# Last 42 feed-forward rows in one matmul group, w2 tails on two row halves, and three rotating weight buffers

**Profiler page.** The page is one execution under the profiler, slowest core; times in us unless marked ns, Lnnn a source line. Parts: engine busy times, 40 slices in busy tenths (PEclk is TensorE's granted clock), DMA queues, the critical chain, the costliest instruction groups (busy, mean ns, idle before and its releaser), DMA issues.

```text
span 2220.3 us, 30970 instructions; the slowest of 8 cores (2213.7 to 2220.3 us)
## 1 busy us (share of the span) xinstructions
PE 1958.1 (88%) x10248; PEld 785.0 (35%) x10248; DVE 939.5 (42%) x1373; ACT 992.3 (45%) x1307; POOL 677.6 (31%) x765
## 2 busy tenths in 40 slices
PE   5899999989877777799999999788878999999994
PEld 3233333323322222344444444233223443444341
DVE  3555555545566666434112211345662431133113
ACT  0666666765466756443111111466664331222122
POOL 3344443331376656300000001475661010001101
PEclk9999999989988898899999999899999999999997
DMA  8041010120421010244444445300003465456842
GB/s 125 15 124 20 11 20 10 39 39 10 105 76 58 1 58 1 48 67 76 79 67 77 77 79 102 65 17 11 20 1 50 74 109 106 71 108 125 129 72 89
DMA packets 42874, 134.96 MB, mean 61 GB/s; under 512 B 5856, under 2 KB 10080, under 8 KB 40928
## 3 DMA queue, kind: packets, MB, share of 16 engines
q0 software_dynamic: 28496, 98.68, 27.0%
q1 hardware_dynamic: 14224, 34.30, 4.7%
HBM read 206.46 MB, written 16.78 MB: 101 GB/s over the span
## 4 chain that ended last, share of the span: by engine, by line
PE 73%; DVE 7%; issue 7%; DMA 5%; ACT 5%; POOL 2%; DVEq 0%; ACTq 0%; POOLq 0%; SPq 0%
PE PS L853 14%; PE PS L839 13%; PE PS L840 13%; PE PS L748 5%; PE PS L705 5%; PE PS L647 4%; PE PS L683 3%; PE PS L653 2%; PE PS L767 2%; DMA POOL<-w1P 2%; PE PS L754 2%; PE PS L813 2%; PE PS L660 1%; DVE PS L1037 1%; DMA HF<-xT 1%
## 5 line engine op out<-in xcount | busy, mean ns | idle before, releaser
L839 PE MATMUL PS<-HF,POOL 128*128 128x512 bf16 (+1 forms) x1408 | 534.6, 380 | 14.0 <-DMA POOL<-w1P 9.8
L840 PE MATMUL PS<-HF,POOL 128*128 128x512 bf16 (+1 forms) x1408 | 533.9, 379 | 0.0
L853 PE MATMUL PS<-POOL 128*128 128x512 bf16 (+1 forms) x1408 | 319.2, 381 | 3.9 <-DMA POOL<-w2P 3.7
L1181 DVE SCALAR_TENSOR_TENSOR POOL<-PS,SMALL,POOL 128x512 bf16<-128x512 f32 (+1 forms) x176 | 132.1, 751 | 449.2 <-ACT POOL L1416 449.0
L1416 ACT ACTIVATE POOL<-PS,SMALL 128x512 f32<-128x512 f32 (+1 forms) x176 | 121.2, 689 | 430.5 <-PE PS L840 430.4
L1243 ACT ACTIVATE SQT<-PS,DS 128x1024 bf16<-128x1024 f32 (+1 forms) x231 | 251.9, 1122 | 92.8 <-DVE PS L935 51.3
L1651 POOL DMA_DIRECT2D POOL<-w1P x88 | 46.9, 533 | 592.3 <-PE PS L840 555.6
L839 PEld LDWEIGHTS PS<-HF,POOL 128*128 128x128 bf16 (+1 forms) x1408 | 136.7, 97 | 188.4 <-issue 22.9
L853 PEld LDWEIGHTS PS<-POOL 128*128 128x128 bf16 (+1 forms) x1408 | 132.6, 98 | 191.3 <-issue 48.8
L840 PEld LDWEIGHTS PS<-HF,POOL 128*128 128x128 bf16 (+1 forms) x1408 | 137.4, 98 | 165.7 <-issue 1.2
L1619 POOL TENSOR_TENSOR SQT<-SQT,SMB 128x256 bf16<-128x256 bf16 (+1 forms) x144 | 143.7, 1000 | 126.1 <-ACT SQT L1291 125.8
(11 more groups left out here) (161 smaller groups left out, 2611.1 us busy)
## 6 DMA issues: line engine op xcount, KB each, us to landing
POOL<-w1P POOLq DMA_DIRECT2D x88, 512.0 KB, 5.1
POOL<-w2P POOLq DMA_DIRECT2D x32, 704.0 KB, 6.4
XT<-xT SPq DMA_DIRECT2D x4, 2048.0 KB, 11.7
POOL<-CSH SPq DMA_DIRECT2D x16, 512.0 KB, 3.7
x1spill<-XT SPq DMA_DIRECT2D x4, 2048.0 KB, 9.7
XT<-x1spill POOLq DMA_DIRECT2D x16, 512.0 KB, 10.4
outT<-XT SPq DMA_DIRECT2D x8, 1024.0 KB, 4.7
POOL<-wqkD POOLq DMA_DIRECT2D x8, 512.0 KB, 5.2
```

Source lines behind the costliest of these rows:

```text
L839: e.matmul(a[0:aw], w[:, c, 0, 0:aw], rhs, start=c == 0, stop=c == 7)
L840: mm = e.matmul(g[0:aw], w[:, c, 1, 0:aw], rhs, start=c == 0, stop=c == 7)
L853: mm = e.matmul(y, w[0:kw, kk, :], k.MC[0:kw, kk, 512 * half:512 * half + 512], start=kk == 0, stop=kk == NK - 1)
L1181: e.scalar_tensor_tensor(k.MC[0:aw, kk, 512 * half:512 * half + 512], ffn_bank(k, th, i, 0)[0:aw], lnp(k, l, "b1a")[0:aw, kk:kk + 1], gelu ...
```

**Old kernel.**

| what | value |
|---|---|
| time, median of 3 runs | 2220.1 us (2217.98 to 2225.07) |
| profiled execution, its own time | 2221.86 us |
| its span on the slowest core | 2220.3 us |
| TensorE matmul busy | 1958.1 us, 88% |
| VectorE / ScalarE / GpSimd busy | 42% / 45% / 31% |
| L839 and L840 (w1), count and mean | 1408 each, 380 and 379 ns |
| L853 (w2), count and mean | 1408, 381 ns |
| TensorE idle before L839 for w1 loads | 9.8 us |
| TensorE idle before L853 for w2 loads | 3.7 us |
| w1 load: size, issue to landing | 512 KB, 5.1 us |
| w2 load: size, issue to landing | 704 KB, 6.4 us |
| granted TensorE clock, mean over the core | 0.957 |

**Task.**

```python
HID = int(DIM * 4 * 2 / 3)          # 2730, DIM = 1024
...
h = (h - mu) / jnp.sqrt(var + 1e-05) * lg + lb
h = h @ w1 + b1                     # w1: 1024 x 5460
a, g = jnp.split(h, 2, axis=-1)     # linear rows and gate rows
h = a * jax.nn.gelu(g, approximate=False)
x = x + h @ w2 + b2                 # w2: 2730 x 1024
```

**Patch.** The last 42 linear rows and the last 42 gate rows are packed as columns 0 to 41 and 64 to 105 of one weight tile, so that eight matmuls make both, in one bank. The product of this group is stored at partitions 0 to 41 for the first half of the tokens and at 64 to 105 for the second, and the last 42 rows of w2 are present at both places. The matmuls over these rows are held back to the end of the second half's group, where the two stand next to each other. The weights rotate over three buffers of 6144 bytes a partition, through both layers' w1 and w2 loads in one order; the third lies where two weight tiles of the local attention are, whose loads for layer 1 now wait for the feed-forward's use of it.

```diff
+            gate, lo = (1, 0) if awk == 128 else (0, 64)
+            w1p[k, :, :, gate, lo:lo + awk] = wg_[...]
...
+        w2p[2688 + 64:2730 + 64] = w2[l, 2688:2730]
...
-def w1_view(k, kk):
-    lo = 3072 * (kk % 2)
-    return k.WBQ[:, lo:lo + 2048].rearrange("p (c x j) -> p c x j", c=8, x=2)
...
+def ffn_weights(k, pos):
+    return k.POOL[:, 53248 + 6144 * (pos % 3):59392 + 6144 * (pos % 3)].bitcast(BF16)
+
+def ffn_used(k, l, pos):
+    th, i = divmod(pos, 30)
+    return k.s.w1.at(l, th, 2 * i + 1) if i < NK else k.s.w2.at(l, th, 2 * (i - NK) + 1)
+
+def tail_rows(half):
+    return slice(64 * half, 64 * half + 42)
...
# tensor_ffn
-                e.matmul(a[0:aw], w[:, c, 0, 0:aw], rhs, start=c == 0, stop=c == 7)
-                mm = e.matmul(g[0:aw], w[:, c, 1, 0:aw], rhs, start=c == 0, stop=c == 7)
+                if kk == NK - 1:
+                    mm = e.matmul(a[0:64 + aw], w[:, c, 0, 0:64 + aw], rhs, start=c == 0, stop=c == 7)
+                else:
+                    e.matmul(a, w[:, c, 0, :], rhs, start=c == 0, stop=c == 7)
+                    mm = e.matmul(g, w[:, c, 1, :], rhs, start=c == 0, stop=c == 7)
...
-            for kk in range(NK):
-                kw = w1_width(kk)
-                mm = e.matmul(y, w[0:kw, kk, :], k.MC[0:kw, kk, 512 * half:512 * half + 512],
-                              start=kk == 0, stop=kk == NK - 1)
-            mm.then_inc(*k.s.w2.tick(l, th, n))
+            for kk in range(NK - 1):
+                e.matmul(ffn_bank(k, th, 2 * NK + n, 0), w[:, kk, :],
+                         k.MC[:, kk, 512 * half:512 * half + 512], start=kk == 0, stop=False)
+            if half == 1:
+                if n == 1:
+                    e.wait_ge(*k.s.mtt.at(l, th, 2 * NK - 1))
+                for m in (n - 1, n):
+                    rows = tail_rows(m % 2)
+                    e.matmul(ffn_bank(k, th, 2 * NK + m, 0), w[rows, NK - 1, :],
+                             k.MC[rows, NK - 1, 512 * (m % 2):512 * (m % 2) + 512], start=False,
+                             stop=True).then_inc(*k.s.w2.tick(l, th, m))
...
# gpsimd_local, before the loads of tiles 2 and 3 of w_qk
+    else:
+        e.wait_ge(*k.s.w2.at(0, 1, 11))
...
# gpsimd_ffn
+    for pos in range(60):
+        th, i = divmod(pos, 30)
+        if pos >= 3:
+            e.wait_ge(*ffn_used(k, l, pos - 3))
+            gpsimd_ffn_load(k, e, l, pos)
+        if l == 1 and 18 - 4 * th <= i < NK:
+            gpsimd_add_input(k, e, th, i)
```

More of the change, by code:

```diff
@@ L91, in prepack @@
             w1p[k, :, :, 0, 0:awk] = wa_[:, 128 * k:128 * k + awk].reshape(8, 128, awk).transpose(1, 0, 2)
-            w1p[k, :, :, 1, 0:awk] = wg_[:, 128 * k:128 * k + awk].reshape(8, 128, awk).transpose(1, 0, 2)
+            gate, lo = (1, 0) if awk == 128 else (0, 64)
+            w1p[k, :, :, gate, lo:lo + awk] = wg_[:, 128 * k:128 * k + awk].reshape(8, 128, awk).transpose(1, 0, 2)
         sh[f"w1P{l}"] = np.ascontiguousarray(w1p)
@@ L105, in prepack @@
             seg = b1[l, 2730 + 128 * k: 2730 + min(128 * (k + 1), 2730)]
-            b1g[0:len(seg), k] = seg
+            lo = 0 if k < 21 else 64
+            b1g[lo:lo + len(seg), k] = seg
         sh[f"b1gH{l}"] = b1g
@@ L155 @@
     "ld_wq", "ld_wk", "ld_wl", "ld_wv", "ld_wo", "ld_cq", "ld_ck", "ld_qs",
-    "st_s0", "st_s1", "st_s2", "st_s3", "ld_acc0", "ld_acc1", "st_out", "ld_w1e", "ld_w1o",
-    "ld_w2e", "ld_w2o", "ld_lnp")
+    "st_s0", "st_s1", "st_s2", "st_s3", "ld_acc0", "ld_acc1", "st_out", "ld_f0", "ld_f1", "ld_f2",
+    "ld_lnp")
 Signals = namedtuple("Signals", COMPUTE_SIGNALS + DMA_SIGNALS)
@@ L476, in soft_square, with w1_view, w2_view, ffn_loaded @@
     return k.POOL[:, lo:lo + 1024].bitcast(BF16)
-def w1_view(k, kk):
-    lo = 3072 * (kk % 2)
-    return k.WBQ[:, lo:lo + 2048].rearrange("p (c x j) -> p c x j", c=8, x=2)
-def w2_view(k, d):
-    lo = 3072 * (d % 2)
-    return k.WBQ[:, lo:lo + 2816].rearrange("p (k j) -> p k j", k=22)
+def ffn_weights(k, pos):
+    return k.POOL[:, 53248 + 6144 * (pos % 3):59392 + 6144 * (pos % 3)].bitcast(BF16)
+def w1_view(k, th, kk):
+    return ffn_weights(k, 30 * th + kk)[:, 0:2048].rearrange("p (c x j) -> p c x j", c=8, x=2)
+def w2_view(k, th, d):
+    return ffn_weights(k, 30 * th + NK + d)[:, 0:2816].rearrange("p (k j) -> p k j", k=NK)
+def ffn_loaded(k, l, pos):
+    return (k.s.ld_f0, k.s.ld_f1, k.s.ld_f2)[pos % 3].at(l, pos)
+def ffn_used(k, l, pos):
+    th, i = divmod(pos, 30)
+    return k.s.w1.at(l, th, 2 * i + 1) if i < NK else k.s.w2.at(l, th, 2 * (i - NK) + 1)
 def w1_width(kk):
     return min(128, 2730 - 128 * kk)
+def tail_rows(half):
+    return slice(64 * half, 64 * half + 42)
 def ffn_bank(k, th, n, part):
@@ L827, in tensor_ffn @@
             aw = w1_width(kk)
-            w = w1_view(k, kk)
+            w = w1_view(k, th, kk)
             if half == 0:
-                e.wait_ge(*(k.s.ld_w1o if kk % 2 else k.s.ld_w1e).at(l, th, kk))
+                e.wait_ge(*ffn_loaded(k, l, 30 * th + kk))
             if kk == 0:
@@ L843, in tensor_ffn @@
             d, half = n // 2, n % 2
-            w = w2_view(k, d)
+            w = w2_view(k, th, d)
             if half == 0:
-                e.wait_ge(*(k.s.ld_w2o if d % 2 else k.s.ld_w2e).at(l, th, d))
+                e.wait_ge(*ffn_loaded(k, l, 30 * th + NK + d))
             if n < 2:
-                e.wait_ge(*k.s.mtt.at(l, th, 2 * NK - 2 + n))
+                e.wait_ge(*k.s.mtt.at(l, th, 2 * NK - 4 + n))
             e.wait_ge(*ffn_free(k, l, th, 2 * NK + n))
-            y = ffn_bank(k, th, 2 * NK + n, 0)
-            for kk in range(NK):
-                kw = w1_width(kk)
-                mm = e.matmul(y, w[0:kw, kk, :], k.MC[0:kw, kk, 512 * half:512 * half + 512],
-                              start=kk == 0, stop=kk == NK - 1)
-            mm.then_inc(*k.s.w2.tick(l, th, n))
+            for kk in range(NK - 1):
[9 more added lines that the diff above has]
+                             stop=True).then_inc(*k.s.w2.tick(l, th, m))
 def vector_program(k, e):
@@ L1180, in vector_ffn @@
             e.wait_ge(*k.s.gelu.at(l, th, i))
-            e.scalar_tensor_tensor(k.MC[0:aw, kk, 512 * half:512 * half + 512],
+            rows = tail_rows(half) if kk == NK - 1 else slice(0, 128)
+            e.scalar_tensor_tensor(k.MC[rows, kk, 512 * half:512 * half + 512],
                                    ffn_bank(k, th, i, 0)[0:aw], lnp(k, l, "b1a")[0:aw, kk:kk + 1],
@@ L1415, in scalar_ffn @@
                 e.wait_ge(*k.s.mtt.at(l, 0, 2 * NK - 4 + i))
-            e.activation(gelu_slot(k, i)[0:aw], ffn_bank(k, th, i, 1)[0:aw], AF.Gelu,
-                         bias=lnp(k, l, "b1g")[0:aw, i // 2:i // 2 + 1]).then_inc(*k.s.gelu.tick(l, th, i))
+            last = i // 2 == NK - 1
+            gate = ffn_bank(k, th, i, 0)[64:64 + aw] if last else ffn_bank(k, th, i, 1)
+            lo = 64 if last else 0
+            e.activation(gelu_slot(k, i)[0:aw], gate, AF.Gelu,
+                         bias=lnp(k, l, "b1g")[lo:lo + aw, i // 2:i // 2 + 1]).then_inc(*k.s.gelu.tick(l, th, i))
             if th == 0 and i < 8:
@@ L1587, in gpsimd_local @@
             e.wait_ge(*k.s.dve_l.at(l, "kn", 3, 3))
-            gpsimd_w1(k, e, l, 0, 0)
-            gpsimd_w1(k, e, l, 0, 1)
+            for pos in range(3):
+                gpsimd_ffn_load(k, e, l, pos)
     gpsimd_local_norm(k, e, v, l, NLG - 1)
@@ L1646, in gpsimd_ln_rows, with gpsimd_ffn_load @@
         e.tensor_tensor(dst, tmp, k.RS[:, 2, :], op=ALU.mult).then_inc(*k.s.lapply_p.tick(tag, t, d))
-def gpsimd_w1(k, e, l, th, kk):
-    ld = k.s.ld_w1o if kk % 2 else k.s.ld_w1e
-    e.dma_start(out=w1_view(k, kk), in_=k.w1P[l][kk]).then_inc(*ld.tick(l, th, kk))
-def gpsimd_ffn(k, e, l):
[L1656 to L1672, removed]
+def gpsimd_ffn_load(k, e, l, pos):
+    th, i = divmod(pos, 30)
+    ld = (k.s.ld_f0, k.s.ld_f1, k.s.ld_f2)[pos % 3]
+    if i < NK:
+        e.dma_start(out=w1_view(k, th, i), in_=k.w1P[l][i]).then_inc(*ld.tick(l, pos))
+    else:
+        e.dma_start(out=w2_view(k, th, i - NK), in_=k.w2P[l][i - NK]).then_inc(*ld.tick(l, pos))
+def gpsimd_ffn(k, e, l):
+    for pos in range(60):
+        th, i = divmod(pos, 30)
+        if pos >= 3:
+            e.wait_ge(*ffn_used(k, l, pos - 3))
+            gpsimd_ffn_load(k, e, l, pos)
+        if l == 1 and 18 - 4 * th <= i < NK:
+            gpsimd_add_input(k, e, th, i)
 def gpsimd_add_input(k, e, th, kk):
@@ L1795, in build_program @@
         k.POOL = sb("POOL", [128, 81920], U8)
-        k.WBQ = k.POOL[:, 59392:71680].bitcast(BF16)
         k.ps = [st.enter_context(nc.psum_tensor(f"PS{i}", [128, 1024], F32)) for i in range(4)]
```

**Outcome.** Change in run time: -1.8%.

The changed kernel takes 2181.1 us (median of 4 runs, 2180.05 to 2182.65) against 2219.8 us before: a ratio of 0.9819, 95% interval 0.9806 to 0.9832, 38.8 us less. The profiled execution took 2180.95 us with a span of 2179.4 us on core 7, the slowest there as before. In the experiments, executions in which one die ran at a lower clock are left out; of the kernel with three buffers alone that leaves two of five times.

The account below looks back on a forecast made before the run. TensorE was taken to set the time in both feed-forward stages, through its matmul slots and few waits. Savings of 16 + 13 + 10 = 39 us gave about 2182 us, between 2175 and 2196; faster 0.95.

Parts of the forecast that it names:

- The last linear and gate rows in one group: End of each w1 part: 16 full-width matmuls instead of 32 save 3.9 us in each of four passes, 16 us.
- The w2 tails side by side: Product with w2: 42-row matmuls run together, a pair of groups costs about 9.5 us instead of 9.92; 32 pairs save 13 us.
- The third buffer: Feed-forward weight loads: of waits of 9.8 us for w1 in the second layer and 3.7 for w2, 10 us taken back.
- Holding the first half's w2 tail back until the second half's: w2 groups: costs little, as its bank is wanted two groups later and the final statistics start with ready rows.
- The way to slower, a lower clock from denser work: Feed-forward: granted clock of 0.95 over 880 us would add 44 us, giving 2226 us; chance of slower 0.02.

**Why the prediction was right, and which terms were not.**

The main cause of the 38.8 us: TensorE, which sets the time in the feed-forward, has fewer matmul slots and changes of matmul height there, and a third weight buffer keeps it from waiting for the loads. Without that buffer the two tail edits together bring almost nothing: with two buffers the kernel took 2216.4 us, with three 2181.1 us. Added to the kernel before one after the other, the third buffer took 16.5 us off the mean feed-forward of the cores, the merged last w1 group 12.4 us and the paired w2 tails 13.1 us, 42.0 us in all.

- **The last linear and gate rows in one group, predicted 16 us.** The slots were counted rightly: 16 matmuls in place of 32, and from the last full matmul to the first of w2 7.65 us became 3.68 in the first pass, which over four passes would be 15.9 us. But the saving is there only with the third buffer. Put into the kernel before alone, with two buffers, it made it slower (2232.3 us, ratio 1.0036): the last group shrank to 3.5 us, the first w2 load had been hidden behind it, and TensorE then waited 2.7 to 5.5 us for it in the four passes of the slowest core. With three buffers the merged group takes 12.4 us off the feed-forward (949.0 to 936.6 us), 3.7 us in each pass less a wait of some 2 us that it brings in layer 1 (see what is left open).
- **The w2 tails side by side, predicted 13 us.** Right, with its mechanism. A pair of groups fell from 9.92 to 9.49 us, 13.8 us over 32 pairs; the whole time differs by 14.8 us from the kernel with three buffers and the tails apart (2195.9 us). With the tails next to each other but on the same rows the kernel took 2185.9 us. So about half is two matmuls on different rows running together, 0.21 us a pair, and half is one change from full to short matmuls and back instead of two, about 0.2 us a pair.
- **The third buffer, predicted 10 us.** This term was mis-sized, and in two ways. It counted the waits for loads seen before, 9.8 and 3.7 us on the slowest core, and took most of them back. The kernel before with only the third buffer took 2209.5 and 2210.0 us, so the time did fall by about 10 us, but the mean feed-forward shrank by 16.5 us, and on core 7 by 20.9 (969.9 to 949.0). Beside the 13.5 us of load waits that core lost a wait of 1.7 us for VectorE and two stretches at the lower clock behind waits of 2.3 and 2.5 us: the granted clock was 0.56 to 0.59 for 4 us each time, which cost 1.7 us the first time (that w2 part took 81.0 us instead of 79.3) and by estimate as much the second. The 2.3 us that remain were not traced. And the step did not see the new waits that the shorter last group would have made: with both tail edits in place, going from two to three buffers is worth 35 us. Nothing of that showed in the sum, because the change has all three parts together.
- **Adding the terms.** 16 + 13 + 10 = 39 us met the measured 38.8 us in part by luck: the merged group gave 12.4 us instead of 16, the third buffer 16.5 instead of 10. The feed-forward lost more than the time did, 42.0 us on the mean of the cores and 45.8 on the slowest. What that core did not gain is mostly its start of the feed-forward, 922.1 us instead of 916.2, a range that the cores show with and without the change.
- **Holding the first half's w2 tail back until the second half's, predicted to cost little.** Right: the wait at the start of layer 1's local attention grew from 1.21 to 1.96 us, and the last layer norm with the store took 36.1 us after 36.2.
- **The way to slower, a lower clock from denser work.** Priced at 44 us over 880 us; the feed-forward took 923.5 us, so a clock of 0.95 would have cost some 49. It did not come: the granted clock is 1.00 in all eight w1 and w2 parts after. The clock was lost on the other side, after waits, and removing them gave it back: it is 1.00 in all eight parts of the kernel with only the third buffer too, where the kernel before has 0.98 and 0.99 in two of them on the slowest core.

One wait is left, at the start of layer 1's first w2 part, 2.4 us on the slowest core and 1.5 to 2.8 us on all eight. GpSimd's issue of that load and TensorE's wait, core 7 after the change:

```profile
1824.28 0.56 POOL L1692 DMA_DIRECT2D POOL<-w2P  x1 [5.48 <-issue]
...
1829.61 3.62 PE L863 MATMUL PS<-HF,POOL 128*106 128x512 bf16 x16
1835.64 9.22 PE L877 MATMUL PS<-POOL 128*128 128x512 bf16 x42 [2.41 <-DMA POOL<-w2P]
```

This load took 11.0 us to land, where the median of the w2 loads is 6.6, and only 9 us of work lay between its issue and the wait. In the kernel with the third buffer alone the same load took 11.0 us on the core looked at, but its last w1 group is 3.7 us longer and no core waits there; so the short last group makes this wait too. Why the load is slow is left open: loads that add the spilled input to `XT` are in the same queue just ahead of it, and that these cause it was not tried.

**What to carry to other kernels.**

Before shortening a group of matmuls, look at which load it hides: a load that takes 6 to 7 us behind 3.5 us of work turned a saving of 4 us into a wait of 3.4 to 5.7 us, plus the slow matmuls after it, and the buffer that looked worth its visible waits of some 10 us was then worth 35. Where matmuls over few rows stand between full ones, collect them next to each other and put them on different rows: both steps paid about the same here, 0.2 us a pair each. And price a wait of TensorE by the stretch around it, with the granted clock, not by its length alone.

**What the runs showed of the hardware.**

The clock after a wait. In the kernel before, windows behind a wait of 2.32 us that ended at 1853.92 (last columns: granted clock, DMA share, GB/s):

```profile
1853.90:1856.00 2.10, 2.08 (x6) 0.81 (x7) 0.00 (x0) 0.00 (x0) 0.00 (x0) 0.58 0.83 156
1856.00:1858.00 2.00, 2.00 (x7) 0.72 (x6) 0.00 (x0) 0.00 (x0) 0.00 (x0) 0.59 0.78 155
1858.00:1860.00 2.00, 2.00 (x11) 0.86 (x9) 0.00 (x0) 0.00 (x0) 0.00 (x0) 1.00 0.00 0
```

In the changed kernel, behind a wait of 2.41 us at the same place:

```profile
1835.60:1838.00 2.40, 2.36 (x11) 1.10 (x12) 0.00 (x0) 0.00 (x0) 0.00 (x0) 1.00 1.04 214
1838.00:1840.00 2.00, 2.00 (x11) 0.93 (x10) 0.00 (x0) 0.00 (x0) 0.00 (x0) 1.00 1.07 222
```

Two waits of almost the same length, one followed by 4 us mostly at 1.2 GHz and one by none: the length of the wait alone does not decide. Over all cores, 5 of the 14 waits of 2 us or more in the feed-forward of the kernel before were followed by matmuls at 1.2 GHz, and none of the 7 of the changed kernel. Of the 64 waits for the first w2 load in the two kernels with the merged group and two buffers, 2.7 to 6.3 us long, 61 were followed by matmuls at 1.2 GHz.

Short matmuls between full ones cost beyond their slot: a change to 42 rows and back is 0.2 us, whether one of them stands between (a group of 22 repeats every 4.96 us, and 22 slots of 0.216 are 4.75) or two on the same rows (a pair of groups every 9.71 us, and 44 slots are 9.50).
